# Two linear attentions moved beside edge passes, and part of the logits' source terms gathered by GpSimd

**Profiler page.** The page is one execution under the profiler, slowest core; times in us unless marked ns, Lnnn a source line. Parts: engine busy times, 40 slices in busy tenths (PEclk is TensorE's granted clock), DMA queues, the critical chain, the costliest instruction groups (busy, mean ns, idle before and its releaser), DMA issues. The chain is left out here.

```text
span 8724.9 us, 74385 instructions
## 1 busy us (share of the span) xinstructions
PE 6441.2 (74%) x22206; PEld 3621.3 (42%) x22206; DVE 4647.5 (53%) x11112; ACT 1029.3 (12%) x2395; POOL 3782.1 (43%) x3733
## 2 busy tenths in 40 slices
PE   5756878838688677666769777496788888885786
PEld 4443433326433333355434423264333223433675
DVE  7574467772345455542454577866443586455211
ACT  2211001112100100111220011111001000000121
POOL 1874037705267467334000067300674575673222
PEclk9987556659865666679875576687566999565898
DMA  1101223326233233246001133200332565332554
GB/s 50 41 18 38 94 71 106 105 58 182 73 100 105 62 104 105 56 136 159 8 32 76 46 95 108 58 18 6 111 105 63 163 207 163 102 105 63 166 160 130
DMA packets 335705, 796.30 MB, mean 91 GB/s; under 512 B 79773, under 2 KB 189364, under 8 KB 321146
## 3 DMA queue, kind: packets, MB, share of 16 engines
q0 software_dynamic: 202752, 490.56, 21.3%
q1 hardware_dynamic: 132563, 300.99, 10.2%
HBM read 714.20 MB, written 77.09 MB: 91 GB/s over the span
## 5 line engine op out<-in xcount | busy, mean ns | idle before, releaser
L1843 PE MATMUL bank<-arena 128*125 128x256 f32 (+3 forms) x5824 | 3059.9, 631 | 763.2 <-DMA arena<-TAB,arena 353.5
L1828 POOL DMA_INDIRECT arena<-TAB,arena x2080 | 1967.1, 946 | 1596.7 <-DMA TAB<-arena 957.2
L1843 PEld LDWEIGHTS bank<-arena 128*125 128x125 f32 x5824 | 1248.1, 265 | 2573.6 <-DVE arena L1861 862.9
L1881 DVE TENSOR_TENSOR arena<-bank,arena 125x256 f32 (+3 forms) x2912 | 1359.5, 467 | 1381.0 <-PE bank L1843 1238.2
L1828 POOL DMA_INDIRECT arena<-TABa,arena x832 | 808.3, 972 | 1629.6 <-SPq L138 1374.2
L1861 DVE TENSOR_SCALAR arena<-arena 128x125 f32<-128x125 f32 x2080 | 674.3, 325 | 51.0 <-DMA TAB<-arena 50.9
L1465 POOL DMA_INDIRECT REC<-arena x400 | 471.8, 1180 | 290.1 <-DVE arena L1683 168.4
L1107 PE MATMUL bank<-arena 128*128 128x256 f32 x2048 | 484.9, 393 | 139.0 <-DVE arena L1265 70.7
L1056 POOL DMA_INDIRECT SUM<-arena x192 | 307.7, 1603 | 625.2 <-DVE arena L1277 590.3
L1274 DVE TENSOR_TENSOR arena<-bank,arena 128x512 f32<-128x512 f32 x96 | 66.4, 692 | 925.2 <-PE bank L1121 925.2
L297 PE MATMUL bank<-arena 128*125 128x256 f32 (+2 forms) x1600 | 426.9, 424 | 163.1 <-issue 40.1
(11 more groups left out here) (459 smaller groups left out, 6016.7 us busy)
## 6 DMA issues: line engine op xcount, KB each, us to landing
arena<-L_ffn_pack SPq DMA_DIRECT2D x32, 2054.0 KB, 8.8
arena<-L_ffn_pack SPq DMA_DIRECT2D x64, 1026.0 KB, 5.7
arena<-TAB,arena POOLq DMA_INDIRECT x2080, 2.8
arena<-SLR SPq DMA_DIRECT2D x52, 500.0 KB
arena<-DLR SPq DMA_DIRECT2D x52, 500.0 KB
arena<-TABa,arena POOLq DMA_INDIRECT x832, 2.8
TAB<-arena SPq DMA_DIRECT2D x20, 625.0 KB
arena<-L_ffn_b SPq DMA_DIRECT2D x96, 128.0 KB, 5.5
```

The lines of the kernel that those rows point to most:

```text
L1828: e.indirect_dma_start(out=m.G[k % RING][:, 0:m.width], out_offset=None, in_=m.table[:, :], in_offset=bass.IndirectOffsetOnAxis(ap=eidx[:, ...
L1843: e.matmul(ps[0:P, 0:m.full], m.S[k % SRING], m.G[k % RING], start=True, stop=True).then_inc(*put("pass_p", m.g, "summed", k))
L1881: e.tensor_tensor(o, banks.of(m.g, "added", k)[0:P, 0:m.full], o, ALU.add).then_inc(*put("pass_v", m.g, "added", k))
```

**Starting point.**

| what | value |
|---|---|
| median of 3 runs | 8725.7 us (8723.53 to 8730.71) |
| profiled execution | 8726.65 us |
| its span, first to last instruction | 8724.9 us |
| TensorE busy | 6441.2 us, 74% |
| VectorE busy | 4647.5 us, 53% |
| GpSimd busy | 3782.1 us, 43% |
| ScalarE busy | 1029.3 us, 12% |
| mean granted clock of TensorE | 0.736 |

**Computes.**

```python
# layers 0 and 2, graph attention (H = 4 and 8 heads)
logits = leaky_relu(a_src[src] + a_dst[dst], 0.2)        # one per edge and head
# layer 1, linear attention beside a hypergraph convolution
k = softmax(k, axis=2)                                   # over the nodes
out = (k^T v)^T q @ W_out + b_out
# layer 3, linear attention beside three graph convolutions
k, v = layer_norm(k), layer_norm(v)                      # per head of 64
out = q @ (k^T v / S) @ wo.T + bo
# the convolutions of layers 1 and 3: msg = h[src] * w, summed by dst
```

**Patch.**

- **Layer 1's attention** loses its stage. Its TensorE and VectorE steps become generators that yield a due chunk number before each step; `pass_pe` and `pass_dve` of pass `c1a` run what is due ahead of each chunk (`beside`). Its evacuations go to ScalarE, which is idle in that pass. The maximum is taken stretch by stretch, and the output bias is added five tiles at a time. The loads of the first weight and bias come first, then the attention's, then the rest.
- **Layer 3's attention** likewise runs beside pass `d3a`. The mean's subtraction is folded into the key and value weights once (`l3_weights_dve`). The weights `W2` and `W3` are loaded after its last output, because the space is used by the attention.
- The pass takes PSUM banks 0 to 3, the attention 4 to 7 (`LOW`, `HIGH`, `PROJ`, `PAIR`).
- **Logits.** The source terms are also written to DRAM (`a.terms`), 16 bytes (layer 0) or 32 bytes (layer 2) a node, before the source stage ends. For the last 9 groups of layer 0 and the last 12 of layer 2, GpSimd gathers them by indirect DMAs, one per chunk (`logits_pool`), from the start of the logits stage. For those groups only `DLR` is loaded and compared, and only the destination's matmuls and reductions are left.

```diff
+    def beside(steps):
+        due = [next(steps, None)] if steps else [None]
+        def upto(k):
+            while due[0] is not None and due[0] <= k:
+                due[0] = next(steps, None)
+        return upto
+    LOW, HIGH, PROJ, PAIR = dict(lo=0, hi=4), dict(lo=4, hi=8), dict(lo=4, hi=6), dict(lo=6, hi=8)
...
-    def pass_pe(e, m):
+    def pass_pe(e, m, steps=None):
+        upto = beside(steps)
         for k in range(KC):
-            ps, before = banks.take(m.g, "added", k)
+            upto(k)
+            ps, before = banks.take(m.g, "added", k, **(LOW if steps else {}))
...
+        upto(9 * KC)
...
     def l3_mix_pe(e):
         g = "m3"
-        heads_pe(e, g)
+        yield 0
+        e.wait_ge(*of(g, "centred"))
+        for u in range(len(UNITS) + 1):
+            if u < len(UNITS):
+                t0, k = UNITS[u]
+                for j in range(5):
+                    yield U3 * u + 4 * j
+                    lin_n_pe(e, g + "kv"[k], XT, 2, m3W[1 + k], D, (t0 + j,), sem="mix_p", **PROJ)
+            if u and u % 2 == 0:
...
+                for j in range(5):
+                    yield U3 * u + 18 + j
...
         for ci, (n0, w) in enumerate(CH):
-            i = ci % 2
-            queries_pe(e, g, ci, (g, "kvs", 1))
+            c0 = U3 * len(UNITS) + 24 + 19 * ci
...
+    def l3_weights_dve(e):
+        e.wait_ge(*of("m3", "loads"))
+        for W in m3W[1:]:
+            v = W.rearrange("p k (h c) -> p (k h) c", c=64)
+            settle(e, e.tensor_reduce(m3mean, v, AX, ALU.add), "mix_v")
+            settle(e, e.tensor_scalar(m3mean, m3mean, 1.0 / 64, None, ALU.mult), "mix_v")
+            settle(e, e.tensor_tensor(v, v, bcast(m3mean, 64, 2), ALU.subtract), "mix_v", "m3", "centred")
+        e.tensor_tensor(X, X, bcast(m3bo, T), ALU.add).then_inc(*put("mix_v", "m3", "biased"))
...
     def source_sp(e, a):
-        e.wait_ge(*of(a.g, "table"))
+        e.wait_ge(*of(a.g, "term"))
+        e.dma_start(rows(a.terms, P), a.asT).then_inc(*land("gat_t", a.g, "terms"))
+        e.wait_ge(*of(a.g, "terms"))
...
+    def logits_pool(e, a):
+        e.wait_ge(*of(a.g, "terms"))
+        for k in range(16 * a.looks, KC):
+            if k > 16 * a.looks + 7:
+                e.wait_ge(*of(a.g, "term", k - 8))
+            e.indirect_dma_start(out=a.as_[:, k, :], out_offset=None, in_=a.terms[:, :],
+                                 in_offset=bass.IndirectOffsetOnAxis(ap=eidx[:, k:k + 1], axis=0)).then_inc(
+                *land("logit_g%d" % (k % 8), a.g, "term", k))
...
     def logits_pe(e, a):
-            for c in range(16 // per):
+            for c in range(16 // per if i < a.looks else 0):
...
     def l3_gnn_sp(e):
+        l3_mix_sp(e)
+        table_sp(e, "d3a", TAB, d3acc, lambda t: ("d3a", "u", t))
...
-        for v, name in ((d3W1, "W1"), (d3W2, "W2"), (d3W3, "W3")):
-            e.dma_start(v, mat(inp["L3_gnn_" + name])).then_inc(*land("deg_w", "d3", "loads"))
+        e.dma_start(d3W1, mat(inp["L3_gnn_W1"])).then_inc(*land("deg_w", "d3", "loads"))
+        e.wait_ge(*of("m3", "mm", T - 1))
+        for v, name in ((d3W2, "W2"), (d3W3, "W3")):
+            e.dma_start(v, mat(inp["L3_gnn_" + name])).then_inc(*land("deg_l", "d3", "later"))
...
     def l3_gnn_pe(e):
-        pass_pe(e, d3pass[0])
+        pass_pe(e, d3pass[0], l3_mix_pe(e))
```

More of the change, by code:

```diff
@@ new lines, in l3_mix_pe @@
+        for ci, (n0, w) in enumerate(CH):
+            c0 = U3 * len(UNITS) + 24 + 19 * ci
+            for oo in range(2):
+                yield c0 + oo
+                ps, before = banks.take(g, "q", ci, oo, **PROJ)
+                if before:
+                    e.wait_ge(*of(*before))
+                for kk in range(2):
+                    ins = e.matmul(ps[:, 0:w], m3W[0][:, kk, oo * 128:(oo + 1) * 128], XT[:, kk, n0:n0 + w],
+                                   start=(kk == 0), stop=(kk == 1))
+                ins.then_inc(*put("mix_p", g, "qmm", ci, oo))
+            for k in range(2):
+                yield c0 + 6 + k
+                e.wait_ge(*of(g, "kvs", k))
+                e.wait_ge(*of(g, "q", ci, k))
+                ps, before = banks.take(g, "r", ci, k, **PAIR)
+                if before:
+                    e.wait_ge(*of(*before))
+                e.matmul(ps[:, 0:w], m3kvs[:, k, :], m3qc[ci % 2][:, k, 0:w], start=True, stop=True).then_inc(
+                    *put("mix_p", g, "rmm", ci, k))
@@ L638, in l1_mix_pe @@
         g = "m1"
-        e.wait_ge(*of(g, "loads"))
         for ci, (n0, w) in enumerate(CH):
-            ps, before = banks.take(g, "kT", ci)
+            yield 8 * ci
+            if ci == 0:
+                e.wait_ge(*of(g, "loads"))
+            ps, before = banks.take(g, "kT", ci, **HIGH)
             if before:
@@ L673, in l1_mix_pe @@
             e.wait_ge(*of(g, "ctx"))
-            e.matmul(ps[:, 0:w], m1ctx, m1qc[i][:, 0:w], start=True, stop=True).then_inc(*put("mix_p", g, "omm", ci))
+            e.matmul(ps[:, 0:w], m1ctx, m1qc[ci % 2][:, 0:w], start=True, stop=True).then_inc(*put("mix_p", g, "omm", ci))
             for j in range(w // P):
+                yield c0 + 11 + 3 * j
                 t = n0 // P + j
-                ps, before = banks.take(g, "out", t)
+                ps, before = banks.take(g, "out", t, **HIGH)
                 if before:
@@ L1851, in pass_act, with pass_dve @@
                 *put("pass_s", m.g, "extra", k))
-    def pass_dve(e, m):
+    def pass_dve(e, m, steps=None):
+        upto = beside(steps)
         offs = []
@@ L2095, in logits_dve @@
                                 ALU.add).then_inc(*put("logit_v", a.g, "ds", i, c))
+        for k in range(KC - 8, KC):
+            e.wait_ge(*of(a.g, "term", k))
         e.wait_ge(*last("logit_v"))
@@ L2308, in l1_gnn_pool, with conv_pe @@
             pass_pool(e, c1pass[g], (g, "table"))
-    def conv_pe(e, g, src, wa, wb, bias, ready=None):
-        e.wait_ge(*of("c1", "loads"))
+    def conv_pe(e, g, src, wa, wb, bias, ready=None, steps=None):
+        e.wait_ge(*of(*(("c1", "loads") if ready else (g, "weights"))))
         if ready:
@@ L2336, in conv_pe, with conv_dve @@
                 ins.then_inc(*put("conv_p", g, "secondmm", ci, oo))
-    def conv_dve(e, g, ba):
-        e.wait_ge(*of("c1", "loads"))
+    def conv_dve(e, g, ba, steps=None):
+        e.wait_ge(*of(*(("c1a", "weights") if steps else ("c1", "loads"))))
         for t in range(0, T, 2):
@@ L2344, in conv_dve @@
         e.wait_ge(*of(g, "zero"))
-        pass_dve(e, c1pass[g])
+        pass_dve(e, c1pass[g], steps)
+        e.wait_ge(*of("c1", "loads"))
         for ci, (n0, w) in enumerate(CH):
```

289 lines of the change are left out of this document (184 added, 105 removed).

**Estimate beforehand.** No engine bounds the kernel throughout; it is a string of stages, priced singly. Savings of 62.7 and 130.0 (logits), 84 and 198 (attentions), about 475 us, less 55 of costs, take 8726.65 to 8306 us; range 8256 to 8395.

**Effect.** Change in run time: -5.1%.

The changed kernel takes 8283.4 us (median of 4 runs, 8273.6 to 8292.4) against 8728.2 (8723.5 to 8730.7): a ratio of 0.9491, 95% interval 0.9474 to 0.9507. The profiled execution took 8280.52 us, its span is 8278.8; that is 446 us less than the profiled execution of before, where 420 were forecast. 8306 us was the forecast, 8256 to 8395 the range.

The account below looks back on a forecast made before the run.

Parts of the forecast that it names:

- Logits, tail: Last groups of both logits stages: the load sets 4.0 us a group, saving 62.7 us in L0, 130.0 in L2.
- Logits, loads beside gathers: Logits group loops: gathers beside the loads lengthen L0's by 3 us (0 to 15), L2's by nothing.
- Cover of the gathers: Both logits stages: gathers at 1.252 us each hide behind the groups, with 70 us to spare.
- Terms' write: End of both source stages: writing the terms to DRAM costs 4 us each, +8 in all (0 to 38).
- TensorE (+15, 0 to 104): Pass d3a: layer 3's added attention matmuls cost 15 us; nothing at full clock, 104 at half.
- tensor_tensor (+17): Pass d3a: 30 VectorE instructions with both operands in SBUF hold up GpSimd's issues, 0.56 us each, 17 us in all.
- The table's queue (+3): Ahead of pass d3a: the table's stores queue behind nine loads instead of six, costing 3 us (0 to 6).
- (a): Rival: TensorE becomes the bound in layer 3's pass, total time 8330 to 8395 us; chance 0.20.
- (b): Rival: the terms' small writes hold both source stages' barriers, +38 us instead of +8, total 8336 us; chance 0.15.
- (c): Rival: in the logits the gathers end after the groups; at 1.9 us a gather, total 8375 us; chance 0.08.
- (d): Rival: 249 TensorE steps put into the two passes serialise them, making the kernel slower, 8943 us; chance 0.02.
- (e): Rival: the attention runs on behind its pass, at most two query chunks, 19 us, total 8325 us; chance 0.03.

Follow-up runs that it names:

- mixed: Against the changed kernel, the same gathered groups spread between full ones, with load buffers of their own, and a third buffer set for layer 0's full groups: 8187.8 us.
- more_gathered: Against the changed kernel, GpSimd gathers the source terms of the last 12 groups of layer 0 (not 9) and 14 of layer 2 (not 12): 8246.4 us.

**Why the prediction was right, step by step.**

**Logits, tail.** Right in kind: the load sets a gathered group, and mixed shows it by hiding the load. 4.0 us was a little short: 4.39 us a group in layer 0 ((1120.42 - 1089.70)/7) and 4.1 in layer 2. What was missing in layer 2 is the entry. The last full group's loads are issued while the last gathers run (until 4610.47), and are one-hot 14.9 us later instead of 10.2 to 11.3 (SyncE's and VectorE's timelines):

```profile
4606.06 0.25 SPq L2154 DMA_DIRECT2D arena<-SLR  x1
...
4620.96 2.06 DVE L2245 TENSOR_SCALAR arena<-arena 125x2048 bf16<-125x2048 bf16 x3 [12.12 <-DMA arena<-STR]
```

TensorE stands idle for 3.5 us ahead of that group, half of layer 2's 7 us; the second gathered group, whose buffer comes free only with the last full one, then waits 6.2 us where the later ones wait 2.0 to 3.3. The forecast had put the gathers' effect on layer 2's loads at nothing, "where TensorE is busy without a gap".

**Logits, loads beside gathers.** Put at +3 (0 to 15) for layer 0. From 899.14 to 1061.01 the full groups come every 11.56 us instead of 10.97, 8 us in 14. About 5 of the 8 us lie in the last pair, whose loads, issued at 1033.63 while the last gathers were under way, were one-hot 15.7 us later instead of 10.0. So the term was mis-sized by 5 us. The loads at the gathers' end are late in every kernel with these groups at the end of the stage (15.4 to 16.7 us in layer 0, 14.9 to 15.4 in layer 2), and not without gathers (10.0 to 10.5); why the end is worse than the middle stays open.

**Cover of the gathers.** 1.252 us a gather was forecast, 1.277 and 1.270 came; the ends, 1039 and 4610 (4741 on the scale of before, since the stage begins 131.3 us earlier), left 83 us in layer 0 and 79 in layer 2, where 70 were forecast. more_gathered found the end of it.

**Terms' write.** The step that took +4 us each was too careful: nil. The nearest row (305 small pieces a us, 10 us, hidden) was the right end of the range, the table's rows the wrong one. The rule of the Trainium skill (DMA: Bandwidth & Descriptors, Specifications), a read-modify-write below 512 bytes, spoke against this step. No run here shows whether it is in the 7.4 us of a write; one write doesn't reach the barrier.

**Layer 1.** 75 forecast, 77.8 measured. Ahead of the pass -83.9 for -81. The five bias adds lengthen five gathers by 2.0 of the pass's 2.4 us, where 3 were forecast. Bursts cost nothing in the pass, and 3.7 us came behind it, where TensorE's clock was lower towards the next pass (0.74 in its last 56 us, 0.83 before); the kernels of the study have -0.6 to 4.1 us there, so it comes and goes.

**Layer 3.** Three terms failed, all towards too little gain. TensorE (+15, 0 to 104): nothing; the low end of the range, as the 512-wide pass had said, and not the 0.58 of the pass's own row. The rows had shown what denser work goes with, and the forecast still paid 15 us. tensor_tensor (+17): 12.0, with 0.40 us each for 0.56; the mechanism was right, its price depends on when a gather begins inside the instruction, and the row of layer 0's attention had another rhythm. The table's queue (+3): it is 2.4 us less. The nine loads cost 6.5 us, but the six of before cost 8.9 (40.5 against 31.6 without any), so the term had the wrong sign; the layer's own large weights were among those six, which fits, but no run shows that they make the difference. The stage and its barrier brought 198.7.

**Rivals.** (a), (b) and (c) are out as above. (d): no gather of d3a waits over 0.8 us for TensorE, so the steps don't serialise. By the letter, though, one sign of being wrong came, that layer 3's gathers wait for TensorE more than for nothing (GpSimd's waits in d3a: total us, times, longest):

```profile
POOL arena L1971 <- PE bank L1988: 68.5, 222, 0.8
POOL arena L1971 <- issue: 58.8, 193, 0.3
```

Before it was 24.8 us for TensorE and 102.3 for nothing. But nearly every wait is the same 0.30 us, whichever it is put down to, and their sum is unchanged. So TensorE frees a buffer later than before and still in time; the sign counted waits where it should have asked whether they grew.

(e): a query stretch takes 24.0 us (6056.88 to 6080.92, 19 chunks), and the time behind the pass is 170.9 us for 170.6: the attention ends with it.

**What to carry to other kernels.**

Work for an idle engine is worth what the stage it leaves loses, so ask what sets that stage once the work is gone: here a load of 500 KB, which was free as soon as its group stood between others instead of at the end. Dense work beside a pass that waits for gathers need not slow it, since the clock may rise with it: look for a row of a denser stretch before paying for a low one. Price a neighbour's interference with a range, from one that begins just before the neighbour's end to one that begins with it, not with a mean from another rhythm.

**What the runs showed of the hardware that was not expected.**

- Added matmuls make the others faster: in d3a one of a chunk's two matmul instructions took 642 ns without the attention (clock 0.58), 457 with it (0.87), 422 with its projections three times (0.93). These are means between its two levels. In the logits of layer 2 the clock stays at the lower one, 0.50 or 1.2 GHz, with TensorE busy for 157.84 of 158.00 us.
- A gather that begins while a tensor_tensor over tiles in SBUF runs ends 0.81 to 0.82 us after it, in all 30 of d3a; one under way before isn't longer.
- GpSimd's indirect gather has nearly one price: 0.95 us and 0.30 to the next, for rows of 16 and 32 bytes as for 1 and 2 KB.
- Writes of 16 and of 32 byte pieces cost the same, 7.4 us for 3,125.
- A tensor_reduce of 1.48 us over a tile in SBUF doesn't touch the gathers; a tensor_scalar of 0.82 us over the same tile does.
